# Halving the first weight pieces, reordering the first fold by contraction quarters, and moving the x load and a cast

### Which function is being tuned?

```python
def _L0_cond_ref(x, lens, target_codes, Wq, Wk, Wv, Wp, bp, cW1, cb1, cW2, cb2, mW1, mb1, mW2, mb2):
    q = x @ Wq
    k = x @ Wk
    v = x @ Wv
    attn = jax.nn.softmax(jnp.einsum('btd,bTd->btT', q, k) * scale, axis=-1)
    attn_out = jnp.einsum('btT,bTd->btd', attn, v) @ Wp + bp
    cms_out = jax.nn.gelu(attn_out @ cW1 + cb1, approximate=False) @ cW2 + cb2 + target_embed
    concat = jnp.concatenate([attn_out, cms_out], axis=-1)
    modifier = jax.nn.gelu(concat @ mW1 + mb1, approximate=False) @ mW2 + mb2
    return jnp.clip(x + cms_out + modifier, 0.0, 1.0)
```

### What was edited?

The first halves (512 columns, one quarter of the contraction) of the first fold's pieces 0 and 2 are loaded, copied and subtracted ahead of the second halves, with semaphores of their own. The first fold is computed with the contraction outermost, so that all four output tiles take a quarter before the next quarter is touched, and all four end together. x is loaded batch by batch, the first batch behind the splits of the third fold and the second behind those of the fourth; each split or residual waits for its own batch. VectorE's cast of mean_w stands ahead of the folds instead of behind all weight splits.

```diff
--- before.py
+++ after.py
@@ -363,8 +363,11 @@
                                          for name in ("copied", "summed_once", "prepared"))
         fold_in = [sem(f"fold_in{i}") for i in range(4)]
         fold_done, fold_raw = sem("fold_done"), sem("fold_raw")
+
+        first_in, first_hi, first_lo = [sem(f"first_in{n}") for n in range(2)], sem("first_hi"), sem("first_lo")
         fold_out = [sem("fold_out0"), sem("fold_out1")]
-        x_in, x_early, x_res, x_kept = (sem(n) for n in ("x_in", "x_early", "x_res", "x_kept"))
+        x_in = [sem(f"x_in{b}") for b in range(GROUP)]
+        x_early, x_res, x_kept = (sem(n) for n in ("x_early", "x_res", "x_kept"))
         small_in, role_in, avec_in = sem("small_in"), sem("role_in"), sem("avec_in")
         const_ready, iota_ready, code_ready, hot_ready, cbias_ready = (
             sem(n) for n in ("const_ready", "iota_ready", "code_ready", "hot_ready", "cbias_ready"))
@@ -626,7 +629,11 @@
                     sp.wait_ge(x_final, r * GROUP * KT + n + 1)
                     sp.dma_start(to[:, n // KT, n % KT, :], xs[:, n // KT, n % KT, :]).then_inc(done, 16)
 
-            for q in range(N_FOLD):
+            for half in range(2):
+                for n, q in enumerate(FOLD_ORDER[:2]):
+                    cols = slice(half * T, (half + 1) * T)
+                    sp.dma_start(fold_staging[:, n, cols], fold_w[q, :, cols]).then_inc((fold_in if half else first_in)[n], 16)
+            for q in range(2, N_FOLD):
                 if q >= 4:
                     sp.wait_ge(w_lo, q - 3)
                 sp.dma_start(fold_staging[:, q % 4, :], fold_w[q - q % 4 + FOLD_ORDER[q % 4]]).then_inc(fold_in[q % 4], 16)
@@ -774,11 +781,10 @@
 
             def residual(r, b):
 
-                if b == 0:
-                    if r == 0:
-                        pool.wait_ge(x_in, 16)
-                    else:
-                        pool.wait_ge(x_res, 16 * r)
+                if r == 0:
+                    pool.wait_ge(x_in[b], 16)
+                elif b == 0:
+                    pool.wait_ge(x_res, 16 * r)
                 pool.wait_ge(added, added_at(r, CH - 1, b, KT - 1))
                 pool.dma_start(xs[:, b, :, :], pc[:, b, :, :], accum_op=ALU.add).then_inc(res_added[b], 16)
 
@@ -844,6 +850,22 @@
                     hi, lo = fold_piece(f, 2 * half + k // 2)
                     return hi[:, k % 2, :], lo[:, k % 2, :]
 
+                if f == 0:
+
+                    for k in range(KT):
+                        if k == 0:
+                            pe.wait_ge(first_lo, 2)
+                        elif k < 3:
+                            pe.wait_ge(w_lo, 2 * k)
+                        (lh, ll), (rh, rl) = operand(0, k), operand(1, k)
+                        for m in range(KT):
+                            cols = slice(m * P, (m + 1) * P)
+                            pe.matmul(bank[m][:, :], lh[:, cols], rh, start=k == 0, stop=False)
+                            pe.matmul(bank[m][:, :], lh[:, cols], rl, start=False, stop=False)
+                            done = pe.matmul(bank[m][:, :], ll[:, cols], rh, start=False, stop=k == KT - 1)
+                            if k == KT - 1:
+                                done.then_inc(fold_done, 1)
+                    return
                 for m in range(KT):
                     if f >= 2:
                         pe.wait_ge(fold_raw, 4 * (f - 2) + m + 1)
@@ -1252,6 +1274,8 @@
                 src = xs if r == 0 else pc
                 if r:
                     act.wait_ge(x_early, 16 * r)
+                else:
+                    act.wait_ge(x_in[b], 16)
                 for k in range(0, KT, 2):
                     act.activation(xa[:, 4 * b + k:4 * b + k + 2, :], src[:, b, k:k + 2, :], ACT.Copy).then_inc(x_hi, 1)
 
@@ -1610,9 +1634,14 @@
             def fold_hi(f):
                 if f >= 2:
                     act.wait_ge(fold_done, KT * (f - 1))
+                if f == 0:
+                    for n, q in enumerate(FOLD_ORDER[:2]):
+                        act.wait_ge(first_in[n], 16)
+                        act.activation(fold_piece(0, q)[0][:, 0, :], fold_stage(n)[:, 0, :], ACT.Copy).then_inc(first_hi, 1)
                 for n, q in enumerate(FOLD_ORDER):
+                    k = slice(1, 2) if f == 0 and n < 2 else slice(0, 2)
                     act.wait_ge(fold_in[n], 16 * (f + 1))
-                    act.activation(fold_piece(f, q)[0], fold_stage(n), ACT.Copy).then_inc(w_hi, 1)
+                    act.activation(fold_piece(f, q)[0][:, k, :], fold_stage(n)[:, k, :], ACT.Copy).then_inc(w_hi, 1)
 
             def fold_copy(f):
                 if f >= 2:
@@ -1624,14 +1653,17 @@
                 act.dma_start(folded[f].rearrange("q p n -> p q n"),
                               pc[:, f % 2, :, :].rearrange("p (q k) n -> p q (k n)", q=2)).then_inc(fold_out[f % 2], 16)
 
+            def first_x(b):
+                act.dma_start(xs[:, b, :, :], x_t[0, :, b, :, :]).then_inc(x_in[b], 16)
+
             fold_hi(0)
             fold_hi(1)
-            act.dma_start(xs[:, :, :, :], x_t[0]).then_inc(x_in, 16)
             fold_copy(0)
             fold_hi(2)
+            first_x(0)
             fold_copy(1)
             fold_hi(3)
-            act.wait_ge(x_in, 16)
+            first_x(1)
             x_split(0, 0)
             fold_copy(2)
             for name in ("A0", "A1", "U0", "U1"):
@@ -2135,19 +2167,25 @@
                                       avec[:, row, BE + k:BE + k + 1], ALU.mult, ALU.add).then_inc(x_final, 1)
 
             def fold_lo(f):
+                if f == 0:
+                    for n, q in enumerate(FOLD_ORDER[:2]):
+                        dve.wait_ge(first_hi, n + 1)
+                        hi, lo = fold_piece(0, q)
+                        dve.tensor_tensor(lo[:, 0, :], fold_stage(n)[:, 0, :], f32(hi)[:, 0, :], ALU.subtract).then_inc(first_lo, 1)
                 for n, q in enumerate(FOLD_ORDER):
+                    k = slice(1, 2) if f == 0 and n < 2 else slice(0, 2)
                     dve.wait_ge(w_hi, 4 * f + n + 1)
                     hi, lo = fold_piece(f, q)
-                    dve.tensor_tensor(lo, fold_stage(n), f32(hi), ALU.subtract).then_inc(w_lo, 1)
-
+                    dve.tensor_tensor(lo[:, k, :], fold_stage(n)[:, k, :], f32(hi)[:, k, :], ALU.subtract).then_inc(w_lo, 1)
+
+            dve.wait_ge(iota_ready, 2)
+            dve.tensor_copy(mean_w[:, :], mean_f[:, :]).then_inc(const_ready, 1)
             for f in range(FOLDS):
                 fold_lo(f)
             x_split(0, 0)
             for name in ("A0", "A1", "U0", "U1"):
                 split_lo((0, name))
 
-            dve.wait_ge(iota_ready, 2)
-            dve.tensor_copy(mean_w[:, :], mean_f[:, :]).then_inc(const_ready, 1)
             dve.tensor_copy(feat_f[:, :], feat_i[:, :]).then_inc(code_ready, 1)
             dve.wait_ge(small_in, 32)
             dve.tensor_copy(code_f[:, :], code_i[:, :]).then_inc(code_ready, 1)
```

### What does the profiler show before the change?

One profiled execution on the slowest core, in us unless ns is written; L12 is line 12 of the kernel. 1 busy time (PEld: TensorE's weight loads), 2 busy tenths in 40 slices (PEclk: granted clock), 3 DMA queues, 4 the chain that ended last, 5 costly groups with the idle time before them and its releaser, 6 DMA issues.

```text
span 2128.4 us, 24934 instructions
## 1 busy us (share of the span) xinstructions
PE 2076.7 (98%) x9112; PEld 1695.8 (80%) x9112; DVE 1617.5 (76%) x1927; ACT 1095.2 (51%) x1623; POOL 742.0 (35%) x704
## 2 busy tenths in 40 slices
PE   8999999999999999999999999999999999999997
PEld 6888887888787887888887888788888888778884
DVE  4358878777867878877776887977686888887676
ACT  5256635454447654544553755544444666354444
POOL 1243336663002234766100232655400042455520
PEclk9999999999999999999999999999999999999999
DMA  8892243443212323443303222312130323321211
GB/s 299 236 233 85 96 116 93 118 108 88 104 67 82 122 74 88 125 120 89 119 26 131 87 70 83 74 60 60 48 121 6 144 73 108 85 60 50 60 60 40
DMA packets 170984, 207.77 MB, mean 98 GB/s; under 512 B 9152, under 2 KB 135616, under 8 KB 166864
## 3 DMA queue, kind: packets, MB, share of 16 engines
q1 hardware_dynamic: 164448, 174.35, 25.1%
q0 software_dynamic: 5184, 25.54, 6.6%
q10 hardware_dynamic: 1232, 6.29, 0.8%
HBM read 185.18 MB, written 53.48 MB: 112 GB/s over the span
## 4 chain that ended last, share of the span: by engine, by line
PE 81%; DVE 12%; ACT 3%; issue 3%; DMA 2%; SPq 0%; ACTq 0%; DVEq 0%
PE bank L832 27%; PE bank L834 27%; PE bank L833 27%; DVE ring L1678 2%; DVE vc L1720 2%; DMA fold_staging<-fold_w 1%; DVE pc L1845 1%; ACT ring L1233 1%; DVE lsum L2123 1%; DVE xa L1715 1%; DVE pc L1947 1%; ACT raw L1376 1%; PE bank L1201 0%; DVE xs L2128 0%; DVE xs L2081 0%
## 5 line engine op out<-in xcount | busy, mean ns | idle before, releaser
L1678 DVE TENSOR_TENSOR ring<-stage,ring 128x1024 fp32r<-128x1024 f32 (+1 forms) x288 | 362.5, 1270 | 93.1 <-ACT ring L1233 92.7
L832 PE MATMUL bank<-xa,ring 128*128 128x512 f32 x1016 | 396.7, 390 | 4.3 <-DVE xs L2081 2.1
L833 PE MATMUL bank<-xa,ring 128*128 128x512 f32 x1016 | 395.4, 389 | 0.0
L834 PE MATMUL bank<-xa,ring 128*128 128x512 f32 x1016 | 395.4, 389 | 0.0
L1233 ACT ACTIVATE ring<-stage 128x1024 fp32r<-128x1024 f32 (+1 forms) x288 | 271.4, 963 | 116.1 <-PE bank L834 66.0
L832 PE MATMUL bank<-ph_hi,ring 128*128 128x512 f32 x808 | 317.5, 393 | 6.2 <-issue 2.3
L834 PE MATMUL bank<-ph_hi,ring 128*128 128x512 f32 x808 | 314.6, 389 | 0.0
L833 PE MATMUL bank<-ph_lo,ring 128*128 128x512 f32 x808 | 314.5, 389 | 0.0
L832 PE MATMUL bank<-vc,ring 128*128 128x512 f32 x704 | 275.7, 392 | 9.8 <-DVE ring L1678 6.1
L833 PE MATMUL bank<-vc,ring 128*128 128x512 f32 x704 | 274.1, 389 | 0.0
L834 PE MATMUL bank<-vc,ring 128*128 128x512 f32 x704 | 274.1, 389 | 0.0
(11 more groups left out here) (185 smaller groups left out, 3668.7 us busy)
## 6 DMA issues: line engine op xcount, KB each, us to landing
stage<-mod_w SPq DMA_DIRECT2D x128, 256.0 KB, 3.4
stage<-ready_up SPq DMA_DIRECT2D x28, 896.0 KB, 5.1
stage_pair<-ready_pair SPq DMA_DIRECT2D x12, 1792.0 KB, 9.6
stage<-mod_w SPq DMA_DIRECT2D x32, 512.0 KB, 5.1
ready_up<-cms_w SPq DMA_DIRECT2D x98, 128.0 KB, 3.7
ready_pair<-cms_w SPq DMA_DIRECT2D x42, 256.0 KB, 5.0
ready_up<-ready_up POOLq DMA_DIRECT2D x70, 128.0 KB, 5.2
fold_staging<-fold_w SPq DMA_DIRECT2D x16, 512.0 KB, 5.3
```

Source lines behind the costliest of these rows:

```text
L832: pe.matmul(dst, lh, rh, start=start and n == 0, stop=False, skip_group_check=not start)
L833: pe.matmul(dst, lh, rl, start=False, stop=False, skip_group_check=not start)
L834: done = pe.matmul(dst, ll, rh, start=False, stop=n == last, skip_group_check=not start)
L1678: dve.tensor_tensor(ring_part(key, 1), staged(key), f32(ring_part(key, 0)), ALU.subtract).then_inc(w_lo, 1)
```

### How long did it take before?

| what | before |
| --- | --- |
| median of 3 runs | 2130.74 us (2130.68 to 2132.3) |
| the profiled execution, its own time | 2130.36 us |
| span of the profiled execution | 2128.4 us |
| granted TensorE clock, share of full speed | 0.998 |
| TensorE (PE) busy | 2076.7 us, 98% |
| VectorE (DVE) busy | 1617.5 us, 76% |
| ScalarE (ACT) busy | 1095.2 us, 51% |
| chain of waits that ended last, first shares | PE 81%, DVE 12%, ACT 3% |
| load of a fold piece, 512 KB, issue to landing | 5.3 us median |
| load of x, 2048 KB, one transfer, issue to landing | 11.7 us |

### Faster or slower?

Change in run time: -0.15%.

| what | before | after |
| --- | --- | --- |
| median, 22 executions each | 2132.34 us (2128.88 to 2136.24) | 2128.54 us (2125.74 to 2131.86) |
| ratio after to before | | 0.9985, 95% interval 0.9979 to 0.9991 |
| the profiled execution | 2130.36 us | 2130.59 us |
| its span | 2128.4 us | 2128.7 us |
| first matmul | 8.39 us | 5.80 us |

The change is faster by 0.15% (0.09% to 0.21%), some 3.2 us by the ratio; the medians are 3.8 us apart. The two profiled executions do not show it: they end within 0.3 us of each other, although TensorE passes the join 2.9 us earlier after the change. So one question of this study is where those 2.9 us went in that execution, and whether they go there in the others.

A forecast was written before the change was run, and what follows sets the result against it. TensorE, busy 98% of the span, was taken as the bound; the first fold ending 2.2 to 2.8 us earlier plus about 1.4 us at the join gave 3.6 to 4.2 us off 2130.74: 2126.9 us, range 2125.3 to 2129.2 us.

The forecast's parts named there:

- The start: At the kernel's start: both first halves land by about 4.8 us, first matmul at about 6.2 us, 2.2 us earlier.
- The slow spacing: In the first fold: slow matmul spacing stays for some 3.6 to 5 us, costing 1.7 to 2.3 us; the wait goes.
- Folds 2 to 4 should then have their operands in time: In the later folds: operands arrive in time since the x load leaves their stretch of the DMA queues; no size given.
- The cast: At the join to the attention: with mean_w cast first, the first attention matmul's 1.32 us wait goes, about 1.4 us.
- The attention's second weight A1 done at 49.35 us, "early enough": At the join: A1, the first attention matmul's weights, done at 49.35 us, early enough even for a start near 52 us.
- the slower side: Later x loads delay folded weights: A1 done at 61 us, TensorE waits 9 us, time about 2136 us; given little chance.
- Everything behind the head moves by as much as the head: Behind the join: shortening TensorE's idle times at the start and the join should move everything behind them by as much.

### Why was the prediction right in its sum, and where its steps missed?

The prediction said 3.6 to 4.2 us less and 2126.9 us, with a range of 2125.3 to 2129.2 us. Measured were 2128.54 us against 2132.34 us, by the ratio 3.2 us less (1.9 to 4.5 us). That the sum came out so near is in part luck: the lead that TensorE won in the head (the stretch up to the first attention matmul) reached 4.4 us in one profile, and a part that I had put at nothing was taken back behind it. The absolute time is nearer the range's top since the kernel before, over 22 executions, is 1.6 us slower than over the three that the prediction had.

The main cause of the gain is that TensorE passes from the folds to the attention, at the join, 2.9 to 4.4 us earlier. It started there at 55.96 and 56.20 us in two profiled executions with the old head, and at 53.07, 51.99 and 51.78 us in three with the new one. Elsewhere in the kernel two subtractions of VectorE take now 2.9 and now 4.7 us; with GpSimd's sums held back behind them in both versions, which takes that random cost out, the old head took 2125.7 us (9 executions) and the new one 2122.16 us (5), 3.5 us apart. The fastest execution of the one (2124.33 us) and the slowest of the other (2124.35 us, the only one of the 14 with a granted clock of 0.997 and not 0.998) just touch. In their profiles the lead of 4.42 us at the join is still 4.6 us at the end.

Step by step:

- The start (first matmul at about 6.2 us, 2.2 us earlier): right and a little low, 5.80 us. Two half pieces did land by the time that one full piece had, and a half cost 0.63 us on ScalarE and 0.69 us on VectorE.
- The slow spacing (3.6 to 5 us at 0.43 us per matmul, twelve matmuls per quarter and no wait): right. The first nine matmuls take from 5.80 to 9.75 us, most of them 0.43 us apart, and the rest of the first fold start 0.22 to 0.24 us apart. The trace's granted clock reads 1.00 in that stretch, so the level is read from the spacing. The Trainium skill, "TensorE: Matmul & The Clock Gate", section "Part 1: The HAM clock gate (the "warmup" mystery)", has an idle array start at half its rate, 1.2 GHz, and later go to 2.4 GHz; the spacings of 0.43 and 0.227 us agree with those two levels. The first fold ended 2.99 us earlier, where I had 2.2 to 2.8 us.
- "Folds 2 to 4 should then have their operands in time": missed in part. The second fold waited 0.90 us in one profile of the changed kernel, 0.36 us in another and not at all in the one with the sums held. TensorE now runs ahead of the weights' loads. That the later x load makes room was right, and it was worth more than I gave it: with x loaded as before but all else changed, TensorE waited 3.19 us inside the third fold, the attention started at 55.57 us, and the kernel took 2131.39 us against 2129.76 us before the change (ratio 1.001, 1.0001 to 1.0019; 8 of its 11 executions had a granted clock of 0.996 or 0.997 against 0.998 before, so a part of this may be the clock's). At the join the early start without the moved load gains 0.4 us.
- The cast (1.4 us at the join): the mechanism was right, and without it little of the head comes through. With the cast alone put back behind the weight splits the folds ended 2.8 us earlier, TensorE then waited 3.55 us for the cast and passed the join 0.6 us earlier; the time did not differ from that of the kernel before (ratio 1.0003, 0.9994 to 1.0012), though here too 8 of 11 executions had the lower granted clock. With the cast alone moved, the join came 1.6 us earlier and the times did not resolve it (1.0002, 0.9993 to 1.0011). So the parts are not gains that add up, 1.6 and 0.6 us at the join against 2.9 to 4.4 us together: two gates, the end of the folds and the cast, held the join, and the third, x, held the folds.
- The attention's second weight A1 done at 49.35 us, "early enough": missed in the profiled execution. It was done at 52.97 us and cost 0.6 us there, in the way that I had named for the slower side, at a small size: the second batch of x was issued at 39.17 us, ahead of the folded weights. In two other profiles with the new head A1 was done at 51.30 and 48.50 us and cost nothing. With that load moved behind those weights the first of them, A0, was split at 42.77 us, against 44.35 to 48.25 us in the three profiles.
- Everything behind the head moves by as much as the head: missed. Some later weights, the "ready" ones, are first copied and summed in DRAM. This preparation begins only when the fourth fold's store has landed, and in the six profiles in which ScalarE waited for its first data these came 102 to 104 us later, for joins from 51.78 to 56.20 us. In the profiled execution the preparation began later than before (61.90 against 61.12 us), and TensorE waited 1.74 and 1.13 us near 170 us; all of the lead of 2.9 us went there, with 0.2 us on top. With the preparation started one fold earlier, and no other difference to the changed kernel, these waits vanished and the median fell by a further 2.05 us, from 2128.21 to 2126.16 us (their intervals against the kernel before, 0.9978 to 0.9996 and 0.9965 to 0.9983, overlap a little). The start of the preparation was at 61.90, 60.81 and 58.89 us in three profiles with the new head and at 61.12, 62.86 and 60.50 us in three with the old folds (the last with the cast moved). So it scatters by more than its mean differs, and that it moves with the head is not shown. How much is given back in a typical execution is known from these few profiles only: 2.9 us in one, some 2 us in another, and in the third no more than the kernel before lost at the same place.

The profiled executions before and after end at the same time because that one execution of the changed kernel gave its lead back and each has two slow subtractions of VectorE; the comparison of many executions is what tells of the gain.

### What carries over to other kernels?

When the engine that bounds a kernel is made to start earlier, list every gate up to the next long stretch (here a cast that stood at the end of another engine's queue, and a bulk load in front of the operands), since the last of them decides alone; and look for chains further on that hang on a transfer and not on that engine, as they take the lead back. Place a large load where no load that is waited for stands behind it in time: moved out of the way of the third fold the load of x gained 2.5 to 3.8 us at the join, and its second half then fell in front of the folded weights or of the store. Where single profiles and the mean of many disagree, look for an operation that has two durations, and hold it still in both kernels before comparing.

### What did the runs show of the hardware?

In each of the kernel's four rounds VectorE does a pair of 128x1024 subtractions from SBUF to SBUF beside GpSimd's 128x256 sums. The pair took 2.36 us in all eight rounds of the two profiles in which GpSimd's sums were held until it was done. In the 32 rounds of the eight profiles without that hold it took 4.7 to 4.8 us in 15, 2.9 us in 16 and 2.36 us in one. GpSimd's first sum in the first round, before (slow pair, started at 304.07 us) and after (fast pair, 304.25 us):

```profile
304.25 1.05 POOL L708 TENSOR_TENSOR stage<-stage 128x256 f32<-128x256 f32 x1
```

```profile
305.04 1.03 POOL L715 TENSOR_TENSOR stage<-stage 128x256 f32<-128x256 f32 x1 [0.32 <-DMA stage<-mod_w]
```

The start of the sum is a part of the answer, but not all of it. In the 11 rounds in which the first sum started 0.36 us or more behind the pair, as after, where a transfer held it, no pair was slow. In the 21 rounds in which it started 0.18 to 0.30 us behind, 15 pairs were slow and 6 were fast. One of these six, in the kernel with only the cast moved:

```profile
1328.31 2.90 DVE L1720 TENSOR_TENSOR vc<-pc,vc 128x1024 fp32r<-128x1024 f32 x2 [1.13 <-ACT vc L1259]
...
1328.58 1.55 POOL L708 TENSOR_TENSOR stage<-stage 128x256 f32<-128x256 f32 x1
```

What goes with the outcome is who is held up: GpSimd's first sum took 1.02 to 1.07 us beside each slow pair and 1.53 to 1.64 us in these six fast rounds. What decides it at an equal start is not known. TensorE waits 1.67 to 1.71 us for a slow pair. Holding the sums in all rounds took 5.1 us off the median of the kernel before (2130.81 to 2125.7 us), more than the 3 us that I had expected; two slow pairs account for at most 3.4 us of it, and the rest was not traced. The Trainium skill, "SBUF — State Buffer", section "Who interferes with whom", says that a VectorE instruction with two SBUF inputs and a GpSimd instruction that reads SBUF contend, through a pair of ports that they share under an exclusive lock; durations that jump between a few values, and either the pair or the sum being the longer one, agree with that.

From the issue of a 1 MB store to SyncE's first instruction behind it were 4.0 to 6.1 us in eight profiles, and 7.9 us in the only one where 1 MB of x was issued from the same engine 3.0 us ahead of it.
